# Six segments instead of five in a sorted edge aggregation, and a third of the one-hots made by ScalarE

**Trace summary.** The page is one execution under the profiler, slowest core; times in us unless marked ns, Lnnn a source line. Parts: engine busy times, 40 slices in busy tenths (PEclk is TensorE's granted clock), DMA queues, the critical chain, the costliest instruction groups (busy, mean ns, idle before and its releaser), DMA issues.

```text
span 3020.4 us, 43804 instructions
## 1 busy us (share of the span) xinstructions
PE 1849.4 (61%) x10099; PEld 1454.6 (48%) x10099; DVE 1777.7 (59%) x5652; ACT 913.5 (30%) x4498; POOL 1733.1 (57%) x1769
## 2 busy tenths in 40 slices
PE   4644445545555565566666676556776667667877
PEld 1223333333343344455455555545655556556766
DVE  6554456666666653466666565655655446556876
ACT  2322222233333442232323233332222222221133
POOL 5566655656665666555555555655555555552366
PEclk7656766766666577787788877778787878788998
DMA  4245333333333344376665565546666556666797
GB/s 126 85 134 152 115 103 103 107 100 106 103 108 101 116 124 121 101 203 171 180 172 165 156 166 151 167 137 176 183 172 170 157 153 180 180 179 186 212 273 208
DMA packets 487360, 453.18 MB, mean 150 GB/s; under 512 B 64739, under 2 KB 449909, under 8 KB 487100
## 3 DMA queue, kind: packets, MB, share of 16 engines
q1 hardware_dynamic: 417854, 314.06, 39.4%
q0 software_dynamic: 65952, 123.52, 12.6%
q10 hardware_dynamic: 3294, 12.80, 1.3%
HBM read 320.32 MB, written 129.73 MB: 149 GB/s over the span
## 4 chain that ended last, share of the span: by engine, by line
another core or an unknown queue 34%; DVE 21%; PE 15%; issue 13%; ACT 7%; DMA 4%; POOL 3%; DVEq 2%; SPq 1%; ACTq 0%; POOLq 0%
ACT junk L885 5%; PE bank L1033 5%; DVE hot_dh L630 3%; DVE hot_n L695 3%; DVE acc L722 3%; POOL sorted L542 3%; DVE hot_dl L630 3%; PE bank L979 2%; PE bank L1068 2%; DVE hot_w L630 2%; DMA edge_ring<-in_L_gnn_z_out_dram,out_i 2%; DVE gate_normed L761 1%; PE bank L1049 1%; DVE hot_t L630 1%
## 5 line engine op out<-in xcount | busy, mean ns | idle before, releaser
L542 POOL DMA_INDIRECT sorted<-edge_ring,pos_i x1660 | 1605.0, 967 | 1143.2 <-ACT pos_i L895 609.8
L885 ACT ACTIVATE junk<-bank,mark_col 128x100 bf16<-128x100 f32 x1664 | 549.8, 342 | 1659.9 <-remote 1346.8
L1033 PE MATMUL bank<-piece_ring,hot_n 128*125 128x129 f32 x5320 | 874.7, 318 | 232.2 <-DVE hot_n L695 186.4
L1033 PEld LDWEIGHTS bank<-piece_ring,hot_n 128*125 128x125 f32 x5320 | 815.8, 225 | 321.1 <-DVE hot_n L695 218.7
L695 DVE SCALAR_TENSOR_TENSOR hot_n<-bank,wkey,piece_ring 128x250 f32<-128x250 f32 x1330 | 622.1, 469 | 6.7 <-issue 3.2
L722 DVE TENSOR_TENSOR acc<-bank,acc 125x129 f32 x1330 | 377.0, 283 | 405.2 <-remote 323.6
L1016 PE MATMUL bank<-hot_w,after_b 128*128 128x400 bf16 x416 | 180.0, 433 | 413.9 <-ACT junk L885 384.6
L1056 PE MATMUL bank<-hot_dl,hot_dh 128*125 128x100 bf16 x1661 | 206.4, 277 | 311.8 <-DVE hot_dh L630 259.6
L1056 PEld LDWEIGHTS bank<-hot_dl,hot_dh 128*125 128x125 bf16 x1661 | 179.7, 187 | 344.5 <-DVE hot_dh L630 274.3
L630 DVE TENSOR_TENSOR hot_dl<-dst_parts,bank 128x400 bf16<-128x400 bf16 x416 | 146.9, 353 | 334.1 <-remote 279.2
L885 ACT ACTIVATION_READ_ACCUMULATOR junk<-bank,mark_col 128x1 f32 x1664 | 337.5, 203 | 0.0
(11 more groups left out here) (109 smaller groups left out, 1353.4 us busy)
## 6 DMA issues: line engine op xcount, KB each, us to landing
piece_ring<-sorted SPq DMA_DIRECT2D x1330, 130.0 KB
edge_ring<-in_edge_attr_dram SPq DMA_DIRECT2D x332, 320.0 KB
sorted<-edge_ring,pos_i POOLq DMA_INDIRECT x1660
base<-in_x_dram SPq DMA_DIRECT2D x20, 560.0 KB
out_dram<-base ACTq DMA_DIRECT2D x19, 560.0 KB
out_dram<-base SPq DMA_DIRECT2D x9, 560.0 KB
base<-out_dram SPq DMA_DIRECT2D x9, 560.0 KB
edge_ring<-in_L_gnn_z_out_dram,out_i POOLq DMA_INDIRECT x100
```

What stands on the lines that cost most here:

```text
L542: g.indirect_dma_start(rows, bass.IndirectOffsetOnAxis(index, 0), edge_ring[:, slot, at, :], None).then_inc(s_scatter[slot], 16)
L885: last = a.activation(junk[:, t, :], part[:, t // 2, :, t % 2], ACT.Relu, bias=mark_col[:, :], accum_out=pos_f[:, q % 4, t:t + 1])
L1033: last = t_.matmul(to, hot_n[:, n % HOT_SLOTS, k, :], piece_ring[:, n % PIECE_SLOTS, k, 0:SUM], start=(k == 0), stop=(k == ROW_GROUPS[s] - 1))
```

**Old kernel.**

| what | before |
|---|---|
| median of 3 runs | 3027.64 us (3024.1 to 3030.04) |
| profiled execution | 3022.2 us, span 3020.4 us |
| PE / PEld busy | 1849.4 / 1454.6 us (61% / 48%) |
| DVE busy | 1777.7 us (59%) |
| ACT busy | 913.5 us (30%) |
| POOL busy | 1733.1 us (57%) |
| chain that ended last | unknown queue 34%, DVE 21%, PE 15%, issue 13%, ACT 7%, DMA 4% |

**Computes.**

```python
h = maximum(layernorm(x), 0)
in_deg  = minimum(segment_sum(1, dst), 511)
out_deg = minimum(segment_sum(1, src), 511)
sum3d = segment_sum(edge_attr @ W_sum + b_sum, src)
out = x + h + z_in[in_deg] + z_out[out_deg] + sigmoid(cent @ W_cent + b_cent) \
        + sigmoid(vor @ W_vor + b_vor) + sum3d
```

**Patch.** Six segments take the place of five, the last of 31 quads instead of 46. Of the pieces outside the last 100, every third (`n % 3 == 2`) has its one-hot made on ScalarE by four activations: `off = wkey - key`, then `|iota + off|` for each of the two rows of a partition, then `relu(1 - that)` in place. TensorE waits on the semaphore of the engine that made the one-hot. The assumed costs that place the side work are changed too.

```diff
-SEGMENT_QUADS = (25, 165, 110, 70, 46)
+SEGMENT_QUADS = (25, 155, 100, 65, 40, 31)
+ACT_HOTS = 3
-FOLD_LAG = (4, 6, 6, 6, 2)
-BANK_PIECES = (3, 3, 3, 3, 1)
+FOLD_LAG = (4, 6, 6, 6, 6, 2)
+BANK_PIECES = (3, 3, 3, 3, 3, 1)
-BASE = (0.7, 1.2, 2.5)
+BASE = (0.5, 1.2, 2.2)
-        ... "look": (0.55, 1.4, 0.0), "piece2": (0.75, 0.66, 0.0)}
+        ... "look": (0.55, 1.2, 0.0), "piece2": (0.6, 0.6, 0.45)}
+        def by_act(n):
+            return n % ACT_HOTS == ACT_HOTS - 1 and n < piece0[NS - 1] + ahead
+        def hots_of_act(n):
+            return min(n, piece0[NS - 1] + ahead) // ACT_HOTS
# VectorE, piece(s, c)
-                dve.wait_ge(s_piece_in[n % PIECE_SLOTS], 16 * (n // PIECE_SLOTS + 1))
-                ... v.scalar_tensor_tensor(out=hot_n[...], ...).then_inc(s_hot_n, 1)
+                if not by_act(n):
+                    dve.wait_ge(s_piece_in[n % PIECE_SLOTS], 16 * (n // PIECE_SLOTS + 1))
+                    ... v.scalar_tensor_tensor(out=hot_n[...], ...).then_inc(s_hot_n, 1)
# ScalarE
+            def hot_piece(s, c):
+                n = piece0[s] + c
+                G, k = ROW_GROUPS[s], hots_of_act(n)
+                act.wait_ge(s_lists, s + 1)
+                act.wait_ge(s_piece_in[n % PIECE_SLOTS], 16 * (n // PIECE_SLOTS + 1))
+                a.activation(off[:, k % 2, 0:G], piece_ring[:, n % PIECE_SLOTS, 0:G, KEY], ACT.Identity,
+                             bias=wkey[:, s % 2, c:c + 1], scale=-1.0).then_inc(s_off, 1)
+                if n >= HOT_SLOTS:
+                    act.wait_ge(s_piece, piece_signals_at(n - HOT_SLOTS))
+                act.wait_ge(s_off, k + 1)
+                for g in range(G):
+                    last = a.activation(hot_n[:, n % HOT_SLOTS, g, :], iota_h[:, :, 0], ACT.Abs, bias=off[:, k % 2, g:g + 1])
+                last.then_inc(s_apart, 1)
+                act.wait_ge(s_apart, k + 1)
+                a.activation(hot_n[:, n % HOT_SLOTS, 0:G, :], hot_n[:, n % HOT_SLOTS, 0:G, :], ACT.Relu,
+                             bias=one_col[:, :], scale=-1.0).then_inc(s_hot_a, 1)
 ...
+                    if what == "piece" and by_act(piece0[s] + i):
+                        hot_piece(s, i)
# ScalarE, ahead of the windows of the tail
+            for c in range(ahead):
+                if by_act(piece0[NS - 1] + c):
+                    hot_piece(NS - 1, c)
# TensorE, piece(s, c)
-                pe.wait_ge(s_hot_n, n + 1)
+                if by_act(n):
+                    pe.wait_ge(s_hot_a, hots_of_act(n + 1))
+                else:
+                    pe.wait_ge(s_hot_n, n + 1 - hots_of_act(n + 1))
```

More of the change, by code:

```diff
@@ L24 @@
 EPS = 1e-5
-SEGMENT_QUADS = (25, 165, 110, 70, 46)
-ROW_GROUPS = (2, 2, 2, 2, 2)
+SEGMENT_QUADS = (25, 155, 100, 65, 40, 31)
+ROW_GROUPS = (2, 2, 2, 2, 2, 2)
 SORT_WINDOWS = 100
@@ L61 @@
 BATCHES = (0, 45, 55, 70, 85, 100)
-BASE = (0.7, 1.2, 2.5)
+BASE = (0.5, 1.2, 2.2)
 COST = {"keys": (8.0, 0.0, 0.0), "totals": (0.33, 0.35, 0.0), "starts": (2.0, 0.0, 0.0), "lists": (8.0, 2.0, 0.0),
         "hist": (0.7, 1.0, 0.0), "stats": (0.62, 0.0, 0.0), "degrees": (2.0, 0.0, 0.0), "indegrees": (0.3, 0.0, 0.0),
-        "clear": (0.0, 0.0, 2.5), "node": (2.3, 0.0, 1.3), "look": (0.55, 1.4, 0.0), "piece2": (0.75, 0.66, 0.0)}
+        "clear": (0.0, 0.0, 2.5), "node": (2.3, 0.0, 1.3), "look": (0.55, 1.2, 0.0), "piece2": (0.6, 0.6, 0.45)}
 def gnn_kernel(nc, x, src, dst, edge, cent, vor, z_in, z_out, w_cent, b_cent, w_vor, b_vor, w_sum, b_sum,
@@ L279, in gnn_kernel @@
         hot_n = sb("hot_n", [P, HOT_SLOTS, GMAX, LOC])
+        off = sb("off", [P, 2, GMAX])
+        one_col = ones_f
         sumT = hot_t[:, :, :, :, :].rearrange("p b g w t -> p (b g w t)").bitcast(F32)[:, 0:2 * LOC].rearrange("p (b n) -> p b n", b=2)
@@ L351, in gnn_kernel @@
         s_hot_n = sem("s_hot_n")
+        s_hot_a = sem("s_hot_a")
+        s_off = sem("s_off")
+        s_apart = sem("s_apart")
         s_piece = sem("s_piece")
@@ L690, in piece @@
                     dve.wait_ge(s_lists, s + 1)
-                dve.wait_ge(s_piece_in[n % PIECE_SLOTS], 16 * (n // PIECE_SLOTS + 1))
[L692 to L699, removed]
+                if not by_act(n):
+                    dve.wait_ge(s_piece_in[n % PIECE_SLOTS], 16 * (n // PIECE_SLOTS + 1))
+                    if n >= HOT_SLOTS:
+                        dve.wait_ge(s_piece, piece_signals_at(n - HOT_SLOTS))
+                    G = ROW_GROUPS[s]
+                    v.scalar_tensor_tensor(out=hot_n[:, n % HOT_SLOTS, 0:G, :],
+                                           in0=iota_ps.unsqueeze(1).to_broadcast([P, G, LOC]),
+                                           scalar=wkey[:, s % 2, c:c + 1],
+                                           in1=piece_ring[:, n % PIECE_SLOTS, 0:G, KEY:ROW].to_broadcast([P, G, LOC]),
+                                           op0=ALU.add, op1=ALU.is_equal).then_inc(s_hot_n, 1)
                 lag = FOLD_LAG[s]
@@ L929, in _ @@
                 for what, s, i in side[q] + (after if q == NQ - 1 else []):
-                    if what == "degrees":
+                    if what == "piece" and by_act(piece0[s] + i):
+                        hot_piece(s, i)
+                    elif what == "degrees":
                         ws = slice(*batches[s])
```

**Effect.** Slower: a run takes 12.2% more time than it did.

The changed kernel takes 3393.41 us (3389.93 to 3397.89, eight runs) against 3025.87 us before: a ratio of 1.1216, 95% interval 1.1201 to 1.123. The prediction, 2995 us within 2925 to 3085, missed, and on the wrong side. The profiled execution took 3398.8 us, with a span of 3397.0 us.

What follows compares the result with a forecast made beforehand. The prediction took the loop to be bound by hand-overs from rank to positions to rebase and to stay level; the tail's savings gave 3027.6 - 26 - 6 = about 2995 us, range 2925 to 3085.

Steps and rivals of the forecast that it cites:

- bound by hand-overs: Loop over 416 quads: bound by hand-overs from rank to positions to rebase, no engine full, about 6.65 us a quad.
- the strongest way to the other side: Loop: ScalarE's one-hot between positions and rebase adds 0.3 us in some 390 quads, giving 3113 us; slower had 0.34.
- The four activations: ScalarE's one-hot of a piece: four instructions estimated at 1.3 to 1.9 us, from 0.342 us for a positions activation.
- VectorE's relief: Loop: VectorE loses 293 one-hots net at 0.469 us and gains 130 adds at 0.283 us, about 100 us less.
- TensorE's load: Loop: TensorE gains 130 pieces of four matmul records at 0.19 us, also 100 us.
- the loop stays level: Loop: VectorE's relief of about 100 us set against TensorE's added 100 us, so no change in loop time.
- ScalarE's 550 to 800 us: Loop: 423 one-hots added to ScalarE, 550 to 800 us in all, against 1347 us in which it waits.
- The tail: Ahead of the first finished window: 30 fewer pieces at 0.86 us save about 26 us of the gathers' 80.3 us wait.
- ScalarE's share: Tail: ScalarE making part of the one-hots there saves a few us more, 6 us in the sum.

**Why the prediction was wrong.**

**The main cause: ScalarE's one-hots were put inside a ring that every quad has to go round.** TensorE ranks a quad, ScalarE turns the ranks into positions, TensorE rebases, and only then can the next quad be ranked. TensorE's pieces of the quad lie between rank and rebase. When VectorE made all one-hots, TensorE could do these pieces while ScalarE was at the positions. With every third one on ScalarE, behind the positions of the same quad, TensorE stops in order at the first such piece, and what follows it comes after ScalarE instead of beside it: 703.0 us of waits for ScalarE's one-hots. With the same work on every engine but ScalarE's one-hots made a quad ahead, that wait was 50.8 us and the kernel took 3069.53 instead of 3393.41 us; with all one-hots on VectorE it took 3036.63 us.

**A second ring, which the prediction did not have at all.** ScalarE's row keys wait for loads of edges, and stand ahead of the one-hots. Those loads stand behind the piece loads in the sync queue, which wait for slots that TensorE's pieces free. Before the change a late edge load held up GpSimd's scatters and ScalarE's next positions, but, by the program's order, no piece of the same quad. After it, a piece waits for a one-hot, which waits for a row key, which waits for a load, which waits for pieces. Moving the row keys behind the one-hots alone gave 3184.89 us; issuing the edge loads one quad earlier alone gave 3209.14 us. Of the 368 us by which the changed kernel was slower, they brought back 209 and 184; as both open the same ring, the two do not add up. With the row keys moved, 148 us over the kernel with all one-hots on VectorE are left, with the first ring still closed. Making the one-hots a quad ahead opened both rings, and no run opened the first alone, so the split goes no further. Nor was either move tried in a kernel without ScalarE's one-hots; there the row keys waited 229.7 us for loads and the kernel still took 3036.63 us.

**What the prediction had right.** It said that the loop is bound by hand-overs rather than by one engine's sum, and it named this order as the strongest way to the other side: ScalarE's one-hot is behind the positions and ahead of the rebase. The four activations, estimated at 1.3 to 1.9 us, took 1.60 us from 2801.69 to 2803.29 us in one late quad.

**The step that failed** is "I set VectorE's relief against TensorE's load: the loop stays level". It compared engine sums in a loop that it had just called bound by hand-overs, and it laid ScalarE's 550 to 800 us against 1347 us of ScalarE's waiting as if that time were free. The one-hots did not fit into that time: they ended after the positions, with TensorE standing still for them, 703.0 us in all. VectorE's relief bought nothing either: with 443 one-hots on ScalarE, made a quad ahead, VectorE was busy for 1694.7 us instead of 1842.1 us with all of them, and the kernel took 3069.53 us against 3036.63 us.

**The adverse case was mis-sized.** It priced the way to the other side at 0.3 us in each of 390 quads, 117 us, and reached 3113 us; its range ended below that, at 3085 us. The one-hots on ScalarE cost 3393.41 - 3036.63 = 357 us, 0.84 us for each of the 423 that lie in the loop. The price left out that the pieces behind the first such one-hot (24 matmul records, 5.52 us, in one late quad) no longer overlap with the positions, that the edge loads come into the ring, and that TensorE's clock falls: after 6.00 us of idle time those 24 records ran at a granted clock of 0.50, 0.23 us each, where 20 in the next quad took 0.13 us each at 1.00. In the whole run the pieces kept TensorE busy for 1069.4 us, against 932.3 us for the same 5720 records with all one-hots on VectorE; how much of these 137 us reached the kernel's time was not taken apart. Late quads went from about 6.7 us (119 scatters in 200 us before) to 10.3 us.

**The tail was overrated.** The prediction took 26 us for 30 pieces less ahead of the first finished window, and 6 us for ScalarE's share of their one-hots. The tail shrank by 14.5 us, and the longest wait of GpSimd's gathers, the first, from 80.3 to 64.5 us. With all one-hots on VectorE that wait was 64.0 us, so ScalarE's share brought none. The 80.3 us were not all pieces: 15.8 us for 30 is 0.53 us each, where the prediction had 0.86 (80.3 us over its 90 pieces would be 0.89).

**The added pieces**, with the new placing of the side work, cost more than that gain: with all one-hots on VectorE the loop ended 33 us later than before and the kernel was 0.42% slower (0.19 to 0.64%). So the change would lose a little even without ScalarE's part.

**What stays open.** Before the change, 1347 us of ScalarE's waits for the ranks had no releaser that the profile names, though the rank's matmul had ended by its record (in one quad the record of the rank runs from 2283.68 us for 0.39 us, and the positions begin at 2290.30 us); this fell to 564.5 us. The share of it that is real waiting in the ring was not taken apart. Why the kernel with the one-hots a quad ahead still takes 33 us more than the one with all of them on VectorE, with fewer VectorE instructions, was not tried either.

**What to carry to other kernels.**

Idle time of an engine whose work is one link of a ring is not free time: before moving work to it, ask between which two hand-overs it will land in that engine's order, and which engine behind it has to stop in order. If work has to be moved there, make it a step ahead of its use. Check also what stands ahead of it in the new engine's order, since each wait there (here a DMA that itself waited for the consumer) is inherited by everything behind.

**What the runs showed of the hardware.**

The cost of these ScalarE instructions has a large fixed part: 0.281 us for 2 elements a partition (L924), 0.392 us for 125 (L930) and 0.503 us for 250 (L933), so an estimate of about 0.28 us and 0.9 ns an element.

```profile
L930 ACT ACTIVATE hot_n<-iota_h,off 128x125 f32<-128x125 bf16 x886 | 305.1, 392 | 41.9 <-ACT off L924 1.1 <-issue 0.4
L933 ACT ACTIVATE hot_n<-hot_n,ones_f 128x250 f32<-128x250 f32 x443 | 223.0, 503 | 14.5
L924 ACT ACTIVATE off<-piece_ring,wkey 128x2 f32<-128x2 f32 x443 | 124.7, 281 | 10.8 <-DMA piece_ring<-sorted 10.4 <-issue 0.3
```

(The Trainium skill, ScalarE: Activation LUTs, section "Rules for kernel authors", budgets about 0.3 us an ACTIVATE and about 0.83 ns an element: this trace agrees, with an estimate of 0.51 us from that page for 250 elements against 0.503 us.) VectorE made the same one-hot in one instruction of 0.469 us; ScalarE needed four instructions, 1.47 us of busy time ((305.1 + 223.0 + 124.7)/443).

Unexpected was how much one quad of lead is worth to a load that stands behind others in its engine's order: with nothing but the place of the edge loads changed, the kernel went from 3393.41 to 3209.14 us.
